# Norms in groups of four, four, two and one tile, weight pieces begun one tile earlier, and one scan for eight running sums

**Trace summary.** The page is one execution under the profiler, slowest core; times in us unless marked ns, Lnnn a source line. Parts: engine busy times, 40 slices in busy tenths (PEclk is TensorE's granted clock), DMA queues, the critical chain, the costliest instruction groups (busy, mean ns, idle before and its releaser), DMA issues.

```text
span 1761.2 us, 25031 instructions
## 1 busy us (share of the span) xinstructions
PE 1498.9 (85%) x10173; PEld 1157.7 (66%) x10173; DVE 1127.9 (64%) x1964; ACT 801.0 (45%) x1233; POOL 120.1 (7%) x123
## 2 busy tenths in 40 slices
PE   7998696999930009799999999999999999998998
PEld 6833485854830008676967779687796877866877
DVE  6758997525999988555465564655646556564671
ACT  5646630436888063344344443434344344444220
POOL 6710010010100001000000000000000000000001
PEclk9998897999975559899999999999999999999999
DMA  8520000520010007215345152552615435296000
GB/s 324 220 74 1 0 0 25 168 96 1 1 32 0 0 3 252 63 31 97 56 84 98 34 105 45 92 90 44 112 28 105 77 58 108 33 203 147 0 7 26
DMA packets 275694, 129.31 MB, mean 73 GB/s; under 512 B 249551, under 2 KB 261313, under 8 KB 275581
## 3 DMA queue, kind: packets, MB, share of 16 engines
q1 hardware_dynamic: 275580, 127.73, 31.2%
HBM read 42.69 MB, written 23.73 MB: 38 GB/s over the span
## 4 chain that ended last, share of the span: by engine, by line
PE 70%; DVE 12%; ACT 9%; issue 6%; DMA 2%; SPq 0%; DVEq 0%; POOLq 0%; POOL 0%; ACTq 0%
PE psum L785 29%; PE psum L851 18%; PE psum L600 9%; ACT psum L1007 6%; PE psum L700 6%; PE psum L606 4%; DVE slot_p L1443 2%; DVE small L1446 2%; DVE slot_a L1491 2%; PE psum L675 2%; PE psum L708 2%; DMA slot_b<-in_adj 1%; PE psum L660 1%; DVE slot_p L1405 1%; PE psum L741 1%
## 5 line engine op out<-in xcount | busy, mean ns | idle before, releaser
L851 PE MATMUL psum<-slot_h,slot_p 128*128 128x256 f16 (+2 forms) x2904 | 330.5, 273 | 0.7 <-DMA slot_p<-slot_r 0.7
L785 PE MATMUL psum<-slot_k,slot_v 128*128 128x512 f16 (+2 forms) x1584 | 318.0, 355 | 12.7 <-DVE slot_b L1722 6.9
L851 PEld LDWEIGHTS psum<-slot_h,slot_p 128*128 128x128 f16 (+2 forms) x2904 | 286.1, 99 | 35.4 <-DVE slot_x L1731 1.0
L785 PEld LDWEIGHTS psum<-slot_k,slot_v 128*128 128x128 f16 (+1 forms) x1584 | 156.9, 100 | 156.2 <-DVE slot_b L1722 8.2
L1193 ACT ACTIVATE psum<-psum,small 128x1354 f32<-128x1354 f32 (+1 forms) x88 | 119.9, 1362 | 271.8 <-DVE small L1707 271.8
L1405 DVE SCALAR_TENSOR_TENSOR slot_p<-slot_b,small 128x1354 f32<-128x1354 f32 x126 | 201.1, 1659 | 2.7 <-DVE small L1390 2.7
L1007 ACT ACTIVATE psum<-slot_b,small 128x1354 f32<-128x1354 f32 (+1 forms) x122 | 168.1, 1378 | 37.8 <-DVEq L1400 37.8
L785 PE MATMUL psum<-slot_t,slot_b 128*128 128x170 f16 x2304 | 176.6, 238 | 2.5 <-DVE slot_t L1675 2.5
L785 PEld LDWEIGHTS psum<-slot_t,slot_b 128*128 128x128 f16 x2304 | 173.9, 98 | 3.2 <-DVE slot_t L1675 2.8
L1703 DVE CUSTOM_DVE_ANT_0 psum<-psum,slot_a 128x1354 f32<-128x1354 f32 (+1 forms) x88 | 138.2, 1571 | 37.4 <-PE psum L785 37.3
L720 PE MATMUL psum<-ident,small 128*1 128x128 f32 x4 | 1.2, 395 | 156.2 <-DVE small L1476 156.2
(11 more groups left out here) (229 smaller groups left out, 2314.2 us busy)
## 6 DMA issues: line engine op xcount, KB each, us to landing
slot_a<-bias SPq DMA_DIRECT2D x10, 677.0 KB
slot_b<-adj_transposed SPq DMA_DIRECT2D x10, 677.0 KB, 5.1
slot_b<-weight_parts SPq DMA_DIRECT2D x12, 512.0 KB, 4.1
slot_b<-in_adj SPq DMA_DIRECT2D x2, 2708.0 KB, 13.3
bias<-slot_u SPq DMA_DIRECT2D x8, 677.0 KB, 5.8
adj_transposed<-slot_a SPq DMA_DIRECT2D x2, 2560.0 KB
weight_parts<-slot_k SPq DMA_DIRECT2D x12, 256.0 KB, 2.2
weight_parts<-slot_r SPq DMA_DIRECT2D x12, 256.0 KB, 2.5
```

Source lines behind the costliest of these rows:

```text
L785: last = nc.tensor.matmul(dst, lhs(pl), rhs(pr), start=(first and n == 0 and m == 0), stop=(final and n == len(pieces) - 1 and m == len(PA ...
L851: last = nc.tensor.matmul(dst, pT2[n % 2][0:ROWS[k], part, k, 0:ROWS[i]], vw[0:ROWS[k], other, k, :], start=(part == HI and k == 0 and oth ...
```

**Starting point.**

| | before |
|---|---|
| median of 3 runs | 1764.31 us (1763.39 to 1764.48) |
| the profiled execution | 1763.03 us |
| its span | 1761.2 us |
| TensorE matmul (PE) busy | 1498.9 us, 85% |
| VectorE (DVE) busy | 1127.9 us, 64% |
| ScalarE (ACT) busy | 801.0 us, 45% |
| chain that ended last | PE 70%, DVE 12%, ACT 9%, issue 6%, DMA 2% |

**Computes.**

```python
h = jnp.maximum(_layernorm(x, axis=-1), 0.0)
x = x + _L0_gnn_ref(h, adj, L0_gnn_t, L0_gnn_weight)      # adj @ (h @ W), mixed with h @ W
h = jnp.maximum(_layernorm(x, axis=-1), 0.0)
x = x + _L1_gnn_ref(h, adj, ...)                          # below
h = jnp.maximum(_layernorm(x, axis=-1), 0.0)
x = x + _L2_gnn_ref(h, adj, adj, ...)                     # 8 heads of attention with a bias
h = jnp.maximum(_layernorm(x, axis=-1), 0.0)
x = x + _L3_gnn_ref(h, adj, adj, ...)                     # gated mix of two neighbour sums

# layer 1, the core of it
for s in range(STEPS):                                    # 2 steps
    logits = (Xa @ W1) @ W2 @ (Xa @ W3).T
    # each row keeps its largest softmax values until their sum reaches 0.9, then softmax again
    A = masked_softmax(logits)
    Xf = Rf @ Xf
    Xb = Rb @ Xb
    Xa = A @ Xa
    Z = Z + (Xf @ U1[s] + Xb @ U2[s] + Xa @ U3[s])
Y = X + Z
return layernorm(Y) * gamma + beta
```

**Patch.** The norms after layers 0, 1 and 2 work on tiles 0-3, 4-7, 8-9 and 10, where the third group was tiles 8-10 before. Layer 1's own norm goes over a row in two passes, (x - mean) * gamma and then times 1/std plus `h`, where it took three. The pieces of weights are split in tile t where it was t + 1, the last in tile 10 alone. The running sums of eight values are a scan over all tiles, reset at the first of each eight by a table of zeros and ones, and an add. The sum of the listed values above the cut is kept (`listed`), where it was computed again for the flag of the second step. One register is loaded from a flag and one branch taken where there were two loads and, in the first step, two branches. The table `small` grows by 64 columns. The diff, cut to its core:

```diff
-        SPLIT_AT = {t: (t - 1,) for t in range(1, T - 2)}
-        SPLIT_AT.update({T - 2: (8, 9), T - 1: (10, 11)})
+        GROUPS = [slice(0, 4), slice(4, 8), slice(8, T - 1), slice(T - 1, T)]
+        SPLIT_AT = {t: (t,) for t in range(T - 2)}
+        SPLIT_AT.update({T - 2: (9, 10), T - 1: (11,)})
...
# GpSimd, at the start
+            nc.gpsimd.memset(not_first, 1.0).then_inc(s_not_first, 1)
+            pool.wait_ge(s_not_first, 1)
+            nc.gpsimd.memset(not_first[:, :, 0], 0.0)
...
# ScalarE, end of layer 0
-            norm_std(NORM_1[1], QUAD_TILES[1])
-            norm_rows(NORM_1[1], QUAD_TILES[1])
-            norm_std(NORM_1[2], QUAD_TILES[2])
-            norm_rows(NORM_1[2], QUAD_TILES[2])
+            for tiles in GROUPS[1:]:
+                norm_std(tiles)
+                norm_rows(tiles)
...
# ScalarE, attention(s)
                 for t in range(T):
                     take_pT(s, t)
                     if t:
                         product(t - 1)
-                    if s and t == TL:
-                        product(TL)
-                    between(t)
-                if s == 0:
-                    product(TL)
+                    if s == 0:
+                        for i in SPLIT_AT.get(t, ()):
+                            split_high(i)
+                    elif t == 6:
+                        norm_std(GROUPS[0])
+                    elif t == 8:
+                        norm_std(GROUPS[0])
+                        norm_rows(GROUPS[0])
+                    elif t == 9:
+                        norm_std(GROUPS[1])
+                if s:
+                    norm_std(GROUPS[1])
+                    norm_rows(GROUPS[1])
+                    norm_std(GROUPS[2])
+                product(TL)
+                if s:
+                    norm_std(GROUPS[2])
+                    norm_std(GROUPS[3])
+                    norm_rows(GROUPS[2])
+                    norm_std(GROUPS[3])
+                    norm_rows(GROUPS[3])
...
# ScalarE, end of layer 2
             take_hT(4, (0,), hT3)
-            norm_std(LAST_NORM[2], QUAD_TILES[2])
-            norm_rows(LAST_NORM[2], QUAD_TILES[2], h3)
+            for b in range(2, 4):
+                norm_std(GROUPS[b])
+                norm_rows(GROUPS[b], h3)
             take_hT(4, (1, 2), hT3)
...
# VectorE, end of layer 0
+                if t == 9:
+                    norm_var(s_x0, 10, GROUPS[2])
+                if t == TL:
+                    norm_coef(GROUPS[2])
+                    norm_var(s_x0, T, GROUPS[3])
+                    norm_coef(GROUPS[3])
...
# VectorE, threshold
-                then(nc.vector.tensor_tensor(sum8[:, :, 0], above, top8[:, :, 0], ALU.add))
-                for j in range(1, 8):
-                    then(nc.vector.tensor_tensor(sum8[:, :, j], sum8[:, :, j - 1], top8[:, :, j], ALU.add))
+                then(nc.vector.tensor_tensor_scan(sum8.rearrange("p t s -> p (t s)"),
+                                                  not_first.rearrange("p t s -> p (t s)"),
+                                                  top8.rearrange("p t s -> p (t s)"), 0.0, ALU.mult, ALU.add))
+                then(nc.vector.tensor_tensor(sum8, sum8, above.unsqueeze(2).broadcast_to(wide), ALU.add))
...
-                then(nc.vector.tensor_tensor(quota, goal, above, ALU.subtract))
-                then(nc.vector.tensor_tensor(quota, quota, good, ALU.subtract))
+                then(nc.vector.tensor_tensor(listed, above, good, ALU.add))
+                then(nc.vector.tensor_tensor(quota, goal, listed, ALU.subtract))
...
# VectorE, flags_of_counts
-                link(nc.vector.tensor_tensor(sum8, top8, cut.unsqueeze(2).broadcast_to(wide), ALU.is_gt))
-                link(nc.vector.tensor_tensor(sum8, sum8, top8, ALU.mult))
-                link(nc.vector.reduce_sum(down_to, sum8, AX_X))
-                link(nc.vector.tensor_tensor(down_to, down_to, above, ALU.add))
...
-                link(nc.vector.tensor_tensor(reach, reach, down_to, ALU.add))
+                link(nc.vector.tensor_tensor(reach, reach, listed, ALU.add))
...
+            def any_flag(cols, then):
+
+                then(nc.vector.reduce_max(flags_all[0:1, 0:1], bank(0, cols, 1), AX_X))
+                then(nc.vector.tensor_copy(flags_int[0:1, 0:1], flags_all[0:1, 0:1]))
+                return dve.value_load(flags_int[0:1, 0:1], min_val=0, max_val=1)
...
# VectorE, search
-                link(nc.vector.reduce_max(flags_all[0:1, :], bank(0, 2 * P, 1).rearrange("p (f n) -> p f n", f=2), AX_X))
-                link(nc.vector.tensor_copy(flags_int[0:1, :], flags_all[0:1, :]))
-                lower = dve.value_load(flags_int[0:1, 0:1], min_val=0, max_val=1)
-                tied = dve.value_load(flags_int[0:1, 1:2], min_val=0, max_val=1)
-                with dve.If(lower > 0):
...
-                if s == 0:
-                    with dve.If(lower + tied > 0):
-                        then = chain_of(s_tied[s])
+                some = any_flag((1, 2)[s == 0] * P, link)
+                with dve.If(some > 0):
+                    then = chain_of(s_tied[s])
+                    if s == 0:
+                        lower = any_flag(P, then)
+                        with dve.If(lower > 0):
+                            search_on(s)
...
# VectorE, attention(1): layer 1's own norm and the next
-                    for t in quad:
-                        last = nc.vector.tensor_scalar(x[:, t, :], x[:, t, :], rstd[:, t:t + 1], nmean[:, t:t + 1],
-                                                       ALU.mult, ALU.add)
+                def norm_sum(b):
+
+                    norm_var(s_y_add, 3 * T + range(T)[GROUPS[b]][-1] + 1, GROUPS[b])
+
+                def norm_back(b):
+
+                    tiles = range(T)[GROUPS[b]]
+                    dve.wait_ge(s_gb_in, 32)
+                    for t in tiles:
+                        last = nc.vector.scalar_tensor_tensor(out=x[:, t, :], in0=x[:, t, :], scalar=mean_var[:, t, 0:1],
+                                                              in1=gamma_b, op0=ALU.subtract, op1=ALU.mult)
                     link(last)
+                    norm_inv(GROUPS[b])
+                    dve.wait_ge(s_x_back, 32)
+                    for t in tiles:
                         r = ROWS[t]
-                        last = nc.vector.tensor_tensor(x[0:r, t, :], x[0:r, t, :], gamma_b[0:r, :], ALU.mult)
-                    link(last)
...
-                        nc.vector.tensor_tensor(x[0:r, t, :], x[0:r, t, :], h[0:r, t, :], ALU.add).then_inc(s_x_final, 1)
-                    norm_var(s_x_final, quad[-1] + 1, tiles)
+                        nc.vector.scalar_tensor_tensor(out=x[0:r, t, :], in0=x[0:r, t, :], scalar=rstd[0:r, t:t + 1],
+                                                       in1=h[0:r, t, :], op0=ALU.mult,
+                                                       op1=ALU.add).then_inc(s_x_final, 1)
+                    norm_var(s_x_final, tiles[-1] + 1, GROUPS[b])
...
+                    for b in range(2):
+                        norm_sum(b)
+                        norm_back(b)
+                        norm_coef(GROUPS[b])
+                    norm_sum(2)
+                    norm_back(2)
+                    norm_sum(3)
+                    norm_coef(GROUPS[2])
+                    norm_back(3)
+                    norm_coef(GROUPS[3])
...
# VectorE, end of layer 2
+            norm_var(s_x_add, HEADS * T - 1, GROUPS[2])
             take_hT(4, (0,), hT3)
+            norm_coef(GROUPS[2])
             add_head(HEADS - 1, T - 1)
-            norm_var(s_x_add, HEADS * T, QUAD_TILES[2])
-            norm_coef(LAST_NORM[2], QUAD_TILES[2])
+            norm_var(s_x_add, HEADS * T, GROUPS[3])
+            norm_coef(GROUPS[3])
             take_hT(4, (1, 2), hT3)
```

More of the change, by code:

```diff
@@ L89, in graph_layers @@
         ident = sb("ident", P)
-        small = sb("small", 800)
+        small = sb("small", 864)
         tmp = slot_r[:, 0:4 * D]
@@ L183, in graph_layers @@
         top, neg_top, total, goal, low, cand, mass, good = (table(T) for _ in range(8))
-        kept, kept_inv, above, cut, quota, down_to, cut_inv = (table(T) for _ in range(7))
-        reach, equals = table(T), table(T)
+        kept, kept_inv, above, cut, quota, cut_inv = (table(T) for _ in range(6))
+        reach, equals, listed = table(T), table(T), table(T)
+        not_first = table(8 * T).rearrange("p (t s) -> p t s", t=T)
         top8, sum8 = (table(8 * T).rearrange("p (t s) -> p t s", t=T) for _ in range(2))
@@ L243, in vw_rows @@
             return vw[0:ROWS[pair[-1]], part, pair[0]:pair[-1] + 1, :].rearrange("p t d -> p (t d)")
-        assert at[0] <= 800
+        assert at[0] <= 864
         bias_dram = nc.dram_tensor("bias", (N, N), fp32, kind="Internal").ap()
@@ L249, in graph_layers @@
         adjT_dram = nc.dram_tensor("adj_transposed", (N, N), fp32, kind="Internal").ap()
-        s_x_pad, s_w_in, s_ident, s_ones = (sem(n) for n in ("x_pad", "w_in", "ident", "ones"))
```

(134 more changed lines are left out.)

**Effect.** Run time went down by 1.1%.

The changed kernel takes 1744.38 us (median of 4 runs, 1743.73 to 1744.96) against 1764.39 us before (4 runs): 0.9887 of the time, 95% interval 0.987 to 0.9904, or 20.0 us less.

A forecast was written before the change was run, and what follows sets the result against it. The prediction took the kernel as bound by handovers where TensorE, the busiest engine, stands still; restarts in series add: 5.4 + 1.8 + 1.2 + 3.7 + 2.2 + 1.1 + 2.2 = 17.6 us saved, giving 1747 us, range 1741.5 to 1753.

The forecast's parts named there:

- The norm at the end of layer 1: After the second attention step: tiles 8 and 9 normalized while tile 10 is made; tail 4.5 us, not 10, saving 5.4.
- The norms after layers 2 and 0: Ends of layers 2 and 0: TensorE's wait for three rows shortened in the same way, saving 1.8 and 1.2 us.
- The weight pieces: End of first attention step: piece 11's load issued near 359 us, landing before the last product; restart 3.7 us earlier.
- The scan and the add in place of eight additions: Small VectorE chain of each of two thresholds: the adds become a scan and an add, saving 1.1 us in each.
- the four operations fewer in a flag: Second flag, in the small VectorE chain on the path: four operations leave it, saving 1.1 us.
- the gap ahead of the masks: Issue gaps of 4.6 and 3.6 us: each loses a register load, the first also a branch; about 1.5 and 0.7 saved.
- The way to a slower end: Piece 0's split in tile 0 holds VectorE, eleven masks each 2 us later: +22, 1768.7 us; chance of slower 0.02.

**Why the prediction was right, and where it missed.**

The prediction was 1747 us, 17.6 us saved, in a range from 1741.5 to 1753; measured were 1744.38 us and 20.0 us saved. The main cause of the measured outcome is that TensorE restarts earlier at two places, and at one of them then runs at full clock: from the last sum of layer 1 to the last transposes it is 5.1 us instead of 10.7, and the restart behind the last weight piece came 3.4 us earlier, with 3.1 us less for the 44 product rows behind it. Undoing either costs much of it back: with the pieces split in their old tiles the kernel took 1748.5 us, with three tiles in the last norm 1747.8. That the forecast came within 2.7 us is in part luck: the terms that it summed to 17.6 us measured 15.65 in the traces, and the 3.1 us of the product rows, which it had not named, made up for that.

- The norm at the end of layer 1 was forecast to save 5.4 us because two tiles are normalized while the third is still being made, and the last one needs fewer passes; it saved 5.54. How it came about is finer than forecast. Groups with three passes took 8.96 us from the last sum to the last transposes, two passes with a group of three 9.06, both changes 5.14, neither 10.68. The grouping pays in full only if VectorE is done with the tiles ahead when the last one arrives, and with three passes it took the last one 3.2 us late.
- The norms after layers 2 and 0, forecast at 1.8 and 1.2 us, saved 1.80 and 1.02.
- The weight pieces, forecast to bring the restart 3.7 us earlier, brought it 3.44 us earlier; the load of the last piece was issued at 357.9 us and its split was over before the last product's eviction.
- The scan and the add in place of eight additions were to save 1.1 us in each of two thresholds, and the four operations fewer in a flag 1.1: 1.05, 1.05 and 1.09 us.
- The step that failed is the gap ahead of the masks, where a register load fewer in each step and one branch fewer in the first were to save 1.5 and 0.7 us. It fell from 4.59 to 3.93 us in the first step, and in the second it did not move: 3.57 before, 3.58 after, with one load instead of two. So the load costs nothing that these traces show, the 0.66 us of the first step go with its second branch and the sum of two registers that it tested, and the term is 0.7 us and not 2.2. No run took the branch away by itself.
- What the sum left out is the clock. The 44 product rows behind the last weight piece took 19.14 us instead of 22.22 at equal work. With products that nothing reads in TensorE's two waits ahead of them, the kernel before ran the same 44 in 19.05 us at a clock of 1.00, the pieces still split late; with the pieces put back in their old tiles the changed kernel took 21.82 us for these rows. The Trainium skill, "TensorE: Matmul & The Clock Gate", section "What's actually happening", says that the clock is throttled by default and released by activity. The traces agree: the granted clock was 0.61 behind 3.16 busy us in seven and 1.00 behind 6.33 in 6.9.
- Part of the difference is no merit of the change. From the first mask of the second step to the last sum 1.27 us went, at the clock's rise behind a wait of 145 us that both kernels have: the first 22 product rows there took 6.66 us before and 5.38 after, but 5.58 in the kernel before with the unread products, which changes nothing there. The first products of layer 2 reached their fifth eviction 1.27 us sooner after their start, in 6.13 us instead of 7.40, and this does not go with the shorter stretch from the last sum to the last transposes either: where that stretch took 10.7 us again, in the kernel with the unread products, they took 6.86, and where it took 9.1 us (three tiles in the last norm) and 9.0 us (three passes), 5.97 and 5.89. What sets the clock's rise there stays open.
- Against it stand losses: the second search is 1.2 us longer. Its loop of ten halvings has an idle gap of 0.54 us instead of 0.44 ahead of its first operation in each turn but the first, in the changed kernel and in the three kernels made from it by undoing one part each, which is 0.9 us in all; why the loop's turn is slower was not tried.
- The way to a slower end, that the first piece would hold VectorE and each mask come 2 us later, did not happen. The third mask came 3.2 us later behind the first than before (7.48 us against 4.31), but the fourth stood where it had been (14.36 against 14.32), and the evictions of the first attention step stand 5.96 us apart in both kernels up to the last two.

**What to carry to other kernels.**

At a norm that stands between two stages, split off the tile that arrives last, and then look whether VectorE, in its order, is done with the others when it comes: one change without the other gave 1.7 and 1.6 us of 5.5. Price a shorter wait ahead of a row of matmuls by the wait and by the clock of what follows; here 3.4 us of waiting brought another 3.1 in the products behind the weight piece, and nothing that can be told from chance behind the last norm of layer 1. And look for a price in rows that differ by one thing: the issue gaps of 4.59 and 3.57 us in the kernel before, the first with one branch more, allowed the branch up to 1.0 us; the load stood in both, twice, and had no price in them.

**What the runs showed of the hardware.**

- Seven microseconds with 3.16 us of TensorE's work were followed by a stretch at half clock, 1.2 GHz, and products that nothing reads kept it at 2.4 GHz: the 44 product rows behind went from 22.22 to 19.05 us, and the kernel before took 1761.89 us instead of 1764.03 with more work (ratio 0.999, interval 0.9981 to 1.0, which reaches no change).
- A register load with one branch around a body that is skipped costs VectorE an issue gap of 3.6 to 3.9 us after the flag's conversion, with no operation running, and with two such branches it was 4.59; in each of the two kernels two instruction packets were fetched in the 7 us around the first gap. The Trainium skill, "Runtime: NRT & Kernel Launch", section "Instruction fetch mechanics", says that a taken branch out of the fetched pages must wait for a fetch. The gaps fit it, and no run here separates the fetch from the rest.
- A product of 128x512 in float32 appears as two rows, which follow each other at some 0.43 us at full clock (19.05 us for 44 rows).
